# Attention: the maxima of a pass joined four query tiles at a time

**Profile.** How to read it: one execution, slowest core, us unless ns; L and a number is a source line. 1 busy time by engine, 2 the same in 40 slices (tenths; PEclk the granted TensorE clock), 3 DMA queues, 4 the chain that set the end, 5 groups by cost and what they waited for, 6 DMA issues and landing times. The chain is left out here.

```text
span 2108.8 us, 42654 instructions
## 1 busy us (share of the span) xinstructions
PE 1930.0 (92%) x14231; PEld 843.9 (40%) x14231; DVE 1607.7 (76%) x2929; ACT 1481.7 (70%) x3088; POOL 1297.2 (62%) x1639
## 2 busy tenths in 40 slices
PE   5878999999999999999999999999999455599998
PEld 3431333333333333333333333333333344488887
DVE  3469899999999999999999999999960343574444
ACT  2211899989999899999899998999988211353433
POOL 3347777777777777777777777777760333443331
PEclk9975999999999999999999999999999656599999
DMA  4466576766677766777666677667752443531110
GB/s 113 148 183 179 152 198 190 202 190 181 191 188 211 190 182 192 197 194 200 189 181 191 187 204 198 181 193 193 202 168 75 132 126 106 166 119 43 37 39 16
DMA packets 315813, 338.69 MB, mean 161 GB/s; under 512 B 34303, under 2 KB 288720, under 8 KB 315473
## 3 DMA queue, kind: packets, MB, share of 16 engines
q1 hardware_dynamic: 304352, 312.78, 53.8%
q0 software_dynamic: 4688, 12.71, 2.0%
q10 hardware_dynamic: 6560, 10.49, 1.6%
HBM read 191.19 MB, written 137.22 MB: 156 GB/s over the span
## 5 line engine op out<-in xcount | busy, mean ns | idle before, releaser
L771 DVE TENSOR_REDUCE a_top<-a_m 128x1 f32<-128x512 f32 x2048 | 1273.2, 682 | 106.7 <-PE a_m L632 95.7
L756 ACT ACTIVATE a_p<-a_sc 128x512 f32<-128x512 f32 x2048 | 1109.1, 604 | 136.5 <-PE a_sc L653 55.6
L632 PE MATMUL a_m<-a_mk,a_mq 48*128 48x512 f16 x2048 | 724.8, 394 | 19.5 <-DVE a_top L771 18.0
L671 PE MATMUL a_o<-a_p,a_v 128*32 128x512 f32 x4096 | 546.3, 605 | 0.7 <-ACT a_p L756 0.7
L653 PE MATMUL a_sc<-a_ql,a_kk 51*128 51x512 f16 (+3 forms) x1280 | 414.2, 350 | 0.9 <-ACT a_p L756 0.5
L560 POOL TENSOR_SCALAR a_over<-a_diff 128x512 f32<-128x512 f32 (+2 forms) x384 | 365.8, 953 | 33.6
L653 PE MATMUL a_sc<-a_qr,a_kk 51*128 51x512 f16 (+3 forms) x1152 | 337.2, 346 | 0.2
L742 ACT ACTIVATE a_stage<-a_r 128x384 f32<-128x384 f32 x512 | 250.9, 490 | 72.8 <-PE a_r L625 66.3
L661 PE MATMUL a_sc<-a_ident,a_band 128*128 128x128 f32 x1472 | 274.1, 293 | 0.0
L632 PEld LDWEIGHTS a_m<-a_mk,a_mq 48*128 48x128 f16 x2048 | 191.3, 94 | 145.5 <-DVE a_top L771 88.8
L653 PEld LDWEIGHTS a_sc<-a_ql,a_kk 51*128 51x128 f16 x1280 | 116.6, 93 | 297.2 <-ACT a_p L756 233.7
(11 more groups left out here) (175 smaller groups left out, 2089.2 us busy)
## 6 DMA issues: line engine op xcount, KB each, us to landing
band_rows<-a_stage SPq DMA_DIRECT2D x128, 764.0 KB, 4.6
a_band<-band_rows SPq DMA_DIRECT2D x128, 512.0 KB, 4.5
a_band<-band_rows SPq DMA_DIRECT2D x128, 256.0 KB, 5.4
a_mq<-q_stack SPq DMA_DIRECT2D x64, 192.0 KB, 5.3
a_kk<-k_stack SPq DMA_DIRECT2D x64, 192.0 KB, 3.8
raw<-in_L_ffn_w ACTq DMA_DIRECT2D x10, 1024.0 KB, 5.5
a_v<-v_all SPq DMA_DIRECT2D x32, 256.0 KB, 4.5
a_mk<-k_stack SPq DMA_DIRECT2D x64, 96.0 KB, 5.4
```

Of the source, the lines that this page charges most:

```text
L632: pe.matmul(ring[(4 * T + x) % 3][:], mq[at, k, t * P:(t + 1) * P], mk[at, k, c0:c0 + 4 * P], start=True, stop=True).then_inc(to_take, 1)
L671: mm = pe.matmul(o[VC * g:VC * g + VC, :], v[:, k, j], pb[:, s % 2, 4 * P * g:4 * P * (g + 1)], start=j == 0, stop=True, skip_group_check= ...
L756: act.activation(pb[:, s % 2, 4 * P * bank:4 * P * (bank + 1)], sc[u % 3][:], ACT.Exp, scale=SOFT).then_inc(exps, 1)
L771: dve.tensor_reduce(top[:, k, t, quarter_:quarter_ + 1], ring[(4 * T + x) % 3][:], AX.X, ALU.max).then_inc(taken, 1)
```

**Timings so far.**

- median of three runs: 2110.93 us (2109.68 to 2113.71)
- profiled execution: 2111.42 us, span 2108.8 us
- PE busy (matmul): 1930.0 us, 92%
- DVE busy: 1607.7 us, 76%
- ACT busy: 1481.7 us, 70%
- POOL busy: 1297.2 us, 62%
- `a_top` reductions (L771): 2048 of 682 ns, 1273.2 us

**Computes.**

```python
scores = jnp.einsum('bhid,bhjd->bhij', Q, K) / jnp.sqrt(jnp.asarray(d, q.dtype))
rel_idx = jnp.clip(pos[None, :] - pos[:, None] + MAX_REL, 0, 2 * MAX_REL)
scores = scores + jnp.einsum('bhid,ijd->bhij', Q, rel_table[rel_idx])
attn = jax.nn.softmax(scores, axis=-1)
ctx = jnp.einsum('bhij,bhjd->bhid', attn, V)
```

**Modification.**

`make_guard` keeps only the operation that makes the guard's first term. The two reductions become `join_maxima(y)`, which joins four tiles at a time and is called between the second and third key reduction of the steps 7, 11, 15 and 3, three steps after the last tile of its group. The semaphore `guard_done` then counts ten operations in a pass in place of four.

```diff
-        GUARD_OPS, SPLIT_OPS, TREE_OPS = 4, 4, 10
+        GUARD_OPS, SPLIT_OPS, TREE_OPS = 10, 4, 10
...
+        GROUP = 7
...
+                def join_maxima(y):
+                    g, s = y // 4, y % 4
+                    k, at = g % 2, slice(4 * s, 4 * s + 4)
+                    dve.wait_ge(taken, 4 * (4 * y + 4))
+                    dve.tensor_reduce(top_keys[:, at], top[:, k, at], AX.X, ALU.max).then_inc(guard_done, 1)
+                    dve.wait_ge(tree, TREE_OPS * (y + 1))
+                    if y == 0:
+                        dve.wait_ge(const_done, 4)
+                    dve.tensor_reduce(top_rel[:, at], acc[:, k, at], AX.X, ALU.max).then_inc(guard_done, 1)
+
                 def make_guard(g):
-                    k, done = g % 2, GUARD_OPS * g
-                    dve.wait_ge(taken, 4 * ST * (g + 1))
-                    dve.tensor_reduce(top_keys[:], top[:, k], AX.X, ALU.max).then_inc(guard_done, 1)
-                    dve.wait_ge(tree, 4 * TREE_OPS * (g + 1))
-                    dve.wait_ge(const_done, 4)
-                    dve.tensor_reduce(top_rel[:], acc[:, k], AX.X, ALU.max).then_inc(guard_done, 1)
-                    dve.wait_ge(guard_done, done + 2)
+                    dve.wait_ge(guard_done, GUARD_OPS * g + 8)
                     sem_wait(dve, guard_turned, g)
...
                 def make_guard_right(g):
-                    dve.wait_ge(guard_done, GUARD_OPS * g + 3)
+                    dve.wait_ge(guard_done, GUARD_OPS * g + 9)
...
                     if T < TILES:
                         keys(T, 1)
+                    if T % 4 == GROUP % 4 and T >= GROUP and (T - GROUP) // 4 < TILES // 4:
+                        join_maxima((T - GROUP) // 4)
+                    if T < TILES:
                         keys(T, 2)
```

**Effect.** Change in run time: -1.3%.

| | before | after |
|---|---|---|
| median of four runs | 2111.86 us (2109.68 to 2113.71) | 2082.80 us (2082.35 to 2084.38) |
| profiled execution | 2111.42 us, span 2108.8 us | 2084.38 us, span 2082.5 us |
| length of a pass (median, from one scaling of the guard to the next) | 44.61 us | 43.70 us |

The ratio is 0.9869 with an interval of 0.9850 to 0.9887: 29 us faster. The two profiled executions differ by 27.0 us. A pass is 0.91 us shorter, and from the first scaling of the guard to the last the trace shows 1380.3 us before (200.8 to 1581.1) and 1354.1 us after (199.6 to 1553.7), 26.2 us less: the passes hold the gain.

A forecast was written before the change was run, and what follows sets the result against it. TensorE was taken to bound the attention steps, except once per pass when VectorE's joins held it up. 0.84 less 0.25 gives 0.6 us per pass, 19 us over 32 passes: 2092 us, range 2081 to 2106 in 8 of 10 cases.

The forecast's parts named there:

- TensorE's long step: Attention stage, once per pass: TensorE finds no free buffer, so its step takes 4.06 us, 1.35 us more than the one before.
- the steps of 2.71 us: Attention stage, from one relative-position matmul to the next: TensorE sets the pace at 2.71 us.
- 0.22 us of slack: VectorE's idle time in an attention step, after four key reductions that keep it busy for 2.48 us.
- a burst of VectorE's work: VectorE joins all sixteen tiles ahead of its next key reduction: keys' maxima 0.13 us, band's maxima 0.71 us.
- step 5: The step of each pass where VectorE did the whole joins; the change was to take 0.84 us out of it.
- priced a join at 0.3 us: One small join of four tiles on VectorE: estimated as 0.13 us and a quarter of 0.71 us.
- a join hardly waits for GpSimd: GpSimd's latest batch ends at 748.66; its join would come after two reductions of step 11, near 750.8.
- The reverse: TensorE pays each join in full, 1.2 us for 0.84 us: 2123 us; slower by over 0.2% was given 0.08.
- 0.84 us out of step 5: VectorE's whole joins of keys' and band's maxima leave that step, a gain of 0.84 us per pass.
- 0.25 us for what the joins cost elsewhere: Cost per pass of the two small joins that were not expected to fall into idle time: 0.25 us.
- The one in step 11: Small join among twelve key reductions that run without a gap; expected to cost about 0.15 us per pass.
- the one in step 3: Small join that eats VectorE's slack ahead of the guard; expected to cost about 0.1 us per pass.

**Why the prediction was right, and which of its terms were mis-sized.**

The kernel became 29 us faster (2111.86 to 2082.80 us); 2092 us was predicted, in a range from 2081 to 2106 us. The main cause: VectorE's reductions of a whole pass stood in a row ahead of a key reduction, and TensorE, which has three buffers for the key products, waited for it. What VectorE does in that step besides its key reductions fell from 1.32 to 0.27 us from start to start, and TensorE's long step from 4.06 to 3.07 us. A pass became 0.91 us shorter; over the 31 distances from pass to pass in the traces that is 26.2 of the 27.0 us by which the two profiled executions differ. Of the 0.91 us, about 0.64 us is the burst's, and 0.27 us comes from a meeting with GpSimd that the change ended by chance.

- The prediction said that TensorE sets the steps of 2.71 us, that VectorE follows with 0.22 us of slack in each, and that a burst of VectorE's work turns this over once per pass. This holds. With the same two reductions added in step 9 of the changed kernel, far from the guard, VectorE was taken for 0.75 us, TensorE's next step grew by 0.45 us and the kernel lost about two thirds of a per cent (2101.97 against 2115.79 us for the kernel before, where the change alone gives 0.987 of it).
- It said that the joins leave step 5 and that small ones elsewhere vanish for the most part. It takes both the place and the splitting. The whole joins moved to step 3, not split, kept 0.54 of the 0.91 us per pass (0.993 of the time before), and 0.27 us of that came from an operation of the guard that no longer met GpSimd, not from the joins. The four small joins left in step 5, split but not spread, were slower than before (1.006). That the guard is merely ready earlier is not the cause: moved to step 3 the joins were early, and the burst still cost 0.45 us there. In the kernel before, the trace shows TensorE idle for the guard's terms in no pass, and for the scaled guard once, 0.8 us.
- It priced a join at 0.3 us; one took 0.28 us.
- It said that a join hardly waits for GpSimd, with 2.1 us in hand in step 11; the margin was 2.1 us. (A join stands four steps after the last tile of its group, not three as the section on the change says.)
- The reverse, in which TensorE pays each join in full and the time ends at 2123 us, did not come.

What was wrong is the size of the sum's terms. It took 0.84 us out of step 5, less 0.25 us for what the joins cost elsewhere, which made 0.6 us per pass; the measured figure is 0.91 us. Three terms were off:

- A term was missing. In the kernel before, the guard's second term, 0.17 us by itself, took 0.43 us, because it started inside a GpSimd operation on two tensors and ended with it. With only that term moved two key reductions later, the kernel before became 8 us faster (0.9964, interval 0.9951 to 0.9976), a pass went from 44.61 to 44.34 us and the long step from 4.06 to 3.78 us. The change does not touch this operation, but with the burst gone it falls beside a GpSimd operation with one tensor, so the change got this 0.27 us besides. The reverse was seen as well: with the second term one reduction later in the changed kernel it took 0.62 us, and the kernel was only 15 us faster than before (2100.05 against 2114.86 us).
- The burst gave back less than 0.84 us. From 3.78 us, without that meeting, to 3.07 us in the changed kernel is 0.71 us. The guard's first term now meets GpSimd in its turn and takes 0.18 us from start to start in place of 0.10.
- The joins cost less than 0.25 us. The one in step 11, priced at 0.15 us, lengthened the next step by 0.08 us (2.60 to 2.68 us); the one in step 3, priced at 0.1 us, cost nothing.

The last two errors nearly cancel. That the rest of the gain, 44.34 to 43.70 us or 0.64 us, is close to the predicted 0.6 us is therefore in part luck.

The Trainium skill (SBUF — State Buffer, section "Who interferes with whom") says that a VectorE instruction with two SBUF inputs contends with a GpSimd instruction that reads SBUF, and that the later one blocks until the other ends. The traces agree for GpSimd's operations on two tensors: the blocked term ended 0.03 to 0.04 us after them. They do not for those with one tensor: 0.56 us into a GpSimd `TENSOR_SCALAR` of 0.85 us, which reads SBUF too, the guard's first term took 0.18 us. With the whole joins in step 3 it started 0.14 us into one of 0.84 us; there it took 0.28 us, where the shortest in that run took 0.13 us, but it ended 0.42 us ahead of GpSimd. So it may be held up by such an operation, but not until its end. Here the measurement decides.

**What to carry to other kernels.**

Where a follower engine has a little slack in each step and a short ring, one long piece of work can cost the leader most of what exceeds the slack of one step (here 0.45 us for 0.75 us of work with 0.22 us of slack), while the same work in pieces of about that slack costs little, even if it sums to more (four joins of 0.28 us cost 0.08 us together). In the step of the guard, which stays over 2.71 us even without the burst, the price was nearly one for one: 1.05 us less of VectorE's work gave back 0.99 us. So compare each piece with the slack of its own step, not the totals. When work is moved, look also at what the neighbouring operations on the same engine now run beside: a small operation of 0.17 us cost TensorE 0.27 us per pass for where it started.

**What the runs showed of the hardware that was not expected.**

- VectorE's operations on two SBUF tensors, small ones of 128x16, were held until the end of a GpSimd operation on two tensors that had begun first: they took 0.43 us in place of 0.17 when they started 0.33 us into one of 0.73 us, 0.62 us when they started 0.14 us into one, and 0.75 us in place of 0.18 when they started 0.01 us into one. In a near tie VectorE can also win: with the whole joins in step 3 the second term, recorded as starting 0.02 us into such an operation, took 0.17 us, and GpSimd's took 0.77 us in place of 0.73. VectorE's reductions, with one input, went on beside the same GpSimd operations: 0.68 us for a key reduction, 0.28 us for a join's band reduction.
- The recorded waits did not give the size of the stall: idle time for `a_top` fell by 15.0 us at the matmuls and by 25.3 us at their weight loads, while the passes of the same two executions gave back 26.2 us. The distance between matmuls of one kind, one per step, showed it directly.
